# A decoder layer: another order within a tile, and the last batch's heads moved by products instead of through DRAM

## What was changed

In stage one VectorE does the sum with x and its statistics right after the second copy out of transposed probabilities, and the four row maxima at the end; ScalarE's copy of q stands before the third exponential of group 2 instead of group 1; ScalarE's copy of v waits for VectorE's sum where the sum waited for the copy. GpSimd's preparation of masks and weights begins a tile later. TensorE gets products without a reader at other places. For the last batch, `o2` doesn't go through `o_dram`: products with columns of the identity (`pick`) put numerator and denominator into banks 5 and 4, and VectorE reads them there. The `fill_in` products are gone.

```diff
...
@@ -329,22 +330,11 @@
                                  .rearrange("h (d c) -> h d c", d=DH2),
                                  k6.rearrange("p n t -> p (n t)")).then_inc(sem("k_stored"), 16)
 
-                n = due(t, 16)
-                if n == L - 1:
-                    r = n % RING
-                    sp.wait_ge(sem("o2_first_set"), n + 1)
-                    sp.dma_start(o_dram[n, 0:4:2].rearrange("hb p t -> p hb t"), o2[r][:, 0:4:2, :]
-                                 ).then_inc(sem("o_last_stored"), 16)
-
                 n = due(t, 19)
-                if n is not None:
+                if n is not None and n < L - 1:
                     r = n % RING
                     sp.wait_ge(sem("o2_ready"), n + 1)
-                    if n < L - 1:
-                        sp.dma_start(o_dram[n].rearrange("hb p t -> p hb t"), o2[r][:]).then_inc(sem(f"o_stored{r}"), 16)
-                    else:
-                        sp.dma_start(o_dram[n, 1:4:2].rearrange("hb p t -> p hb t"), o2[r][:, 1:4:2, :]
-                                     ).then_inc(sem("o_last_stored"), 16)
+                    sp.dma_start(o_dram[n].rearrange("hb p t -> p hb t"), o2[r][:]).then_inc(sem(f"o_stored{r}"), 16)
 
                 n = 0 if t == -12 else due(t, -4) or None
                 if n is not None:
...
@@ -401,8 +388,9 @@
                 for _ in range(products):
                     mm(bank[7][:, 0:width], pad[:, 0:P], pad[:, 0:width], start=True, stop=True)
 
+            pe.wait_ge(sem("consts_set"), 1)
+            keep_busy(2, 256)
             pe.wait_ge(sem("ident_loaded"), 16)
-            pe.wait_ge(sem("consts_set"), 1)
 
             def stage1(at):
                 c, a, b, y = at
@@ -419,6 +407,8 @@
                     for h in range(EH):
                         last = nc.tensor.transpose(bank[0][:, h * P:(h + 1) * P], xn1[c[1]][:, h * P:(h + 1) * P], ident[:])
                     last.then_inc(sem("xt_full"), 1)
+                    if n == 0:
+                        keep_busy(1, 256)
 
                 def scores():
 
@@ -540,10 +530,16 @@
                                   prob2[quad][:, g, s, kt * E:(kt + 1) * E], start=kt == 0, stop=kt == 1)
                 last.then_inc(sem("pv2_done"), 1)
 
-            def fill_in(products):
-
-                for _ in range(products):
-                    mm(bank[5][:, 0:E], ident[:], w_up[:, 0, 0:E], start=True, stop=True)
+            def heads_placed(n):
+
+                pe.wait_ge(sem("o2_ready"), n + 1)
+                pe.wait_ge(sem("prob2_ready"), 16 * L)
+                pe.wait_ge(sem("pick_set"), 1)
+                for part, b in ((1, 4), (0, 5)):
+                    for hb in range(4):
+                        last = mm(bank[b][32 * hb:32 * hb + 32, 0:E], pick[:, part], o2[n % RING][:, hb, :], start=True, stop=True,
+                                  skip_group_check=True)
+                    last.then_inc(sem("heads_placed"), 1)
 
             def gate_up(n, group, which):
 
...
@@ -630,6 +623,8 @@
                     for kt in range(2):
                         last = mm(bank[6][:, kt * P:(kt + 1) * P], c_in[n % RING][:, kt * P:(kt + 1) * P], wv2[:], start=True, stop=True)
                     last.then_inc(sem("v_full"), 1)
+                    if n == 0:
+                        keep_busy(3, 512)
 
                 n = due(t, 33)
                 if n is not None:
...
@@ -658,6 +651,9 @@
                     for h in range(EH):
                         last = nc.tensor.transpose(bank[7][:, h * P:(h + 1) * P], xn3[n % RING][:, h * P:(h + 1) * P], ident[:])
                     last.then_inc(sem("xt3_full"), 1)
+
+                if t == SLOTS * (L - 1) + 19:
+                    heads_placed(L - 1)
 
                 n = due(t, 27)
                 if n is not None:
@@ -688,6 +684,8 @@
                     keep_busy(1, 512)
                 elif m == 1:
                     keep_busy(3, 512)
+                elif m == 2:
+                    keep_busy(1, 512)
                 elif n in (0, 1):
                     keep_busy(4, 512)
 
@@ -745,7 +743,7 @@
                     act.wait_ge(sem("max1_done"), 4 * n + g + 1)
                     at_least(act, sem("pt1_full"), 4 * n + g - 3)
                     for h in range(4):
-                        if h == 2 and g == 1 and a:
+                        if h == 2 and g == 2 and a:
                             q_copied()
                         head = 8 * (h // 2) + 2 * g + h % 2
                         last = nc.scalar.activation(prob1[g][:, h, :], bank[2 + g][:, h * P:(h + 1) * P], ACT.Exp,
@@ -780,7 +778,7 @@
                     if n == 0:
                         act.wait_ge(sem("consts_set"), 1)
                     if y:
-                        act.wait_ge(sem("y1_full"), number(y) + 1)
+                        act.wait_ge(sem("y1_ready"), number(y) + 1)
                     act.wait_ge(sem("v1_full"), n + 1)
                     at_least(act, sem("pv1_done"), n - RING + 1)
                     for odd in range(2):
@@ -941,8 +939,6 @@
 
                     yn, yr = number(y), y[1]
                     dve.wait_ge(sem("y1_full"), yn + 1)
-                    if a:
-                        dve.wait_ge(sem("v1_set"), number(a) + 1)
                     dve.wait_ge(sem(f"x_loaded{yn % X_RING}"), 16 * (yn // X_RING + 1))
                     at_least(dve, sem(f"y_placed{yr}"), 16 * y[0])
                     v.tensor_tensor(y1[yr][:], bank[1][:, E:2 * E], x_tile[yn % X_RING][:], ALU.add).then_inc(sem("y1_ready"), 1)
@@ -952,10 +948,13 @@
                     dve.wait_ge(sem("y1_ready"), yn + 1)
                     v.bn_stats(stats2[:, yn, :], y1[y[1]][:]).then_inc(sem("stats2_set"), 1)
 
-                def moments():
+                def mean():
                     yn = number(y)
                     dve.wait_ge(sem("stats2_set"), yn + 1)
                     v.bn_aggr(mv2[:, yn, :], stats2[:, yn, :]).then_inc(sem("mv2_set"), 1)
+
+                def variance():
+                    yn = number(y)
                     dve.wait_ge(sem("mv2_set"), yn + 1)
                     v.tensor_scalar(mv2[:, yn, 1:2], mv2[:, yn, 1:2], EPS, None, ALU.add).then_inc(sem("var2_set"), 1)
 
@@ -985,37 +984,40 @@
                     ln1_stats(ahead)
                 if b:
                     turned_out(1)
+                if y:
+                    summed()
+                    stats()
+                if b:
                     bn, br = number(b), b[1]
                     dve.wait_ge(sem("prob1_ready"), 4 * bn + 4)
                     at_least(dve, sem("r1_full"), bn - RING + 1)
                     v.reciprocal(rden1_s[:], den1[br][:]).then_inc(sem("rden1_s_set"), 1)
+                if y:
+                    mean()
+                if b:
                     dve.wait_ge(sem("rden1_s_set"), bn + 1)
                     v.tensor_reduce(rden1[br].rearrange("p c (h d) -> p (c h) d", d=DH1),
                                     rden1_s[:].unsqueeze(2).unsqueeze(3).broadcast_to([P, HEADS, DH1, 1]),
                                     AX_X, ALU.max).then_inc(sem("rden1_set"), 1)
+                if ahead:
+                    ln1_mean(ahead)
+                if y:
+                    variance()
+                if ahead:
+                    ln1_var(ahead)
                 if a:
                     row_max(0)
                 if b:
                     turned_out(3)
                 if a:
-                    row_max(1)
-                if y:
-                    summed()
-                if a:
-                    row_max(2)
-                if y:
-                    stats()
-                if ahead:
-                    ln1_mean(ahead)
-                if a:
-                    row_max(3)
-                if ahead:
-                    ln1_var(ahead)
-                if y:
-                    moments()
+                    for g in range(1, 4):
+                        row_max(g)
 
             laid_out(4, TILES, stage1)
             dve.wait_ge(sem("w2_loaded"), 16 * 8)
+            dve.wait_ge(sem("ident_loaded"), 16)
+            v.tensor_copy(pick.rearrange("p q (g r) -> p q g r", g=4),
+                          ident[:].rearrange("p (g q r) -> p q g r", g=4, q=4)[:, 0:2]).then_inc(sem("pick_set"), 1)
             v.tensor_scalar(wq2[:], wq2[:], C2, None, ALU.mult)
             v.tensor_scalar(bq_col[:], bq_col[:], C2, None, ALU.mult).then_inc(sem("wq2_scaled"), 1)
             dve.wait_ge(sem("mcol_set"), 1)
...
@@ -1128,18 +1130,28 @@
                 if n is not None:
                     swiglu(n, 1)
 
+                if t == SLOTS * (L - 1) + 19:
+                    n = L - 1
+                    r = n % RING
+                    dve.wait_ge(sem("heads_placed"), 1)
+                    dve.wait_ge(sem("att2_set"), n)
+                    for half in range(2):
+                        cols = slice(half * P, (half + 1) * P)
```

(61 more changed lines are left out.)

## What the kernel has to compute

```python
    x = x + attn(layernorm(x), weight_qkv, weight_out)
    # attn: qkv = einsum('lne,fe->lnf'); 16 heads of 16; causal over l; softmax; weight_out
    x = x + xattn(layernorm(x), ctx, mask, mask, Wq, bq, Wk, bk, Wv, bv)
    #   dot = einsum('bhdt,bhds->bhts', q, k) / sqrt(8)
    #   dot = mask * dot - (1 - mask) * 1e6
    #   out = einsum('bhts,bhds->bhdt', softmax(dot) * mask, v).reshape(b, 128, t)
    x = x + ffn(layernorm(x))
    # ffn: W = (wq - 128) * s; down(silu(gate(x)) * up(x)), 256 -> 704 -> 256
```

## The kernel as it stood

| what | value |
|---|---|
| time, median of 3 | 557.4 us (557.28 to 558.59) |
| the profiled execution's own time | 561.33 us |
| its span | 559.5 us, mean granted clock 0.96 |
| busy PE / DVE / ACT / POOL | 500.5 / 394.4 / 344.7 / 198.4 us |
| busy PE and DVE in 60 to 120 us (stage one) | 52.36 and 43.64 us of 60 |
| the stores of y1 (L274), 16 of them, start at | 40.2 us (first) to 182.7 us (last) |
| L539's 16 products late in the chain | 1.06 us |
| last reciprocals (L1052 x2), then L1138, L1141 | 1.77, 0.44, 0.44 us, ending at 544.33 us |

### Profiler output for the unedited kernel

The page is one execution under the profiler, slowest core; times in us unless marked ns, Lnnn a source line. Parts: engine busy times, 40 slices in busy tenths (PEclk is TensorE's granted clock), DMA queues, the critical chain, the costliest instruction groups (busy, mean ns, idle before and its releaser), DMA issues.

```text
span 559.5 us, 12905 instructions
## 1 busy us (share of the span) xinstructions
PE 500.5 (89%) x4773; PEld 340.3 (61%) x4773; DVE 394.4 (70%) x710; ACT 344.7 (62%) x1042; POOL 198.4 (35%) x263
## 2 busy tenths in 40 slices
PE   4698888988986969769999999999999999999897
PEld 3486666766764434335666666666656666655676
DVE  4477676776776357567878897887887888776342
ACT  1577768767776224665766776676676776566621
POOL 3657657451120143133523523533452452111110
PEclk9899999999999965797999999999999999999999
DMA  5705411121031366367467447556745744610210
GB/s 155 229 4 112 96 31 29 20 37 23 12 55 42 100 154 172 79 170 189 101 164 181 127 138 184 135 137 165 188 110 146 194 106 125 143 60 30 86 57 19
DMA packets 68926, 60.20 MB, mean 108 GB/s; under 512 B 8128, under 2 KB 63232, under 8 KB 68864
## 3 DMA queue, kind: packets, MB, share of 16 engines
q1 hardware_dynamic: 68128, 57.29, 40.1%
q0 software_dynamic: 736, 2.10, 1.6%
HBM read 31.83 MB, written 25.17 MB: 102 GB/s over the span
## 4 chain that ended last, share of the span: by engine, by line
PE 40%; DMA 12%; DVE 4%; ACT 4%; issue 3%; SPq 2%; POOL 2%; ACTq 0%; DVEq 0%; POOLq 0%
PE bank L553 11%; PE bank L539 8%; PE bank L569 6%; DMA o_dram<-ints 6%; PE score L585 4%; PE bank L610 4%; DMA small<-o_dram 4%; DMA k_dram<-small 1%; ACT wide L835 1%; PE bank L678 1%; PE bank L631 1%; DVE small L1052 1%; POOL small L1300 1%; PE bank L402 1%; PE bank L686 1%
## 5 line engine op out<-in xcount | busy, mean ns | idle before, releaser
L835 ACT ACTIVATE wide<-bank 128x512 f32<-128x512 f32 x256 | 139.1, 597 | 53.9 <-PE bank L610 52.7
L1092 DVE TENSOR_REDUCE nmax<-score 128x4 f32<-128x1024 f32 x128 | 154.7, 1217 | 14.4 <-PE score L585 13.8
L539 PE MATMUL bank<-wide,va 128*16 128x256 f32 x1024 | 67.0, 392 | 4.3 <-DVE small L1109 1.2
L610 PE MATMUL bank<-qs,turned 56*128 56x256 bf16 x512 | 53.9, 278 | 3.8 <-ACT wide L835 3.2
L553 PE MATMUL bank<-small,w_gate 128*128 128x128 f32 x352 | 50.4, 286 | 5.2 <-DVE mid L1032 2.9
L585 PE MATMUL score<-turned,qs 56*128 56x256 bf16 x512 | 53.9, 292 | 0.9 <-DMA qs<-q_dram 0.7
L553 PEld LDWEIGHTS bank<-small,w_gate 128*128 128x128 f32 x352 | 42.6, 191 | 15.6 <-ACT small L824 6.7
L1029 DVE SCALAR_TENSOR_TENSOR small<-small,bank 128x256 f32<-128x256 f32 x44 | 18.3, 416 | 45.0 <-ACT small L804 45.0
L553 PE MATMUL bank<-small,w_up 128*128 128x128 f32 x352 | 47.9, 279 | 0.0
L569 PE MATMUL bank<-w_down,mid 128*128 128x256 f32 x168 | 46.4, 398 | 1.3 <-DVE mid L1032 1.2
L751 ACT ACTIVATE small<-score,nmax 128x128 f32<-128x128 f32 x128 | 45.7, 370 | 1.6 <-DVE nmax L938 1.6
(11 more groups left out here) (148 smaller groups left out, 1005.2 us busy)
## 6 DMA issues: line engine op xcount, KB each, us to landing
o_dram<-ints SPq DMA_DIRECT2D x15, 512.0 KB, 5.5
turned<-k_dram SPq DMA_DIRECT2D x32, 224.0 KB
qs<-q_dram SPq DMA_DIRECT2D x32, 224.0 KB
k_dram<-small SPq DMA_DIRECT2D x16, 384.0 KB, 3.7
q_dram<-small SPq DMA_DIRECT2D x16, 384.0 KB, 3.4
small<-o_dram SPq DMA_DIRECT2D x32, 128.0 KB, 2.9
wide<-in_x SPq DMA_DIRECT2D x16, 128.0 KB
x_all<-small SPq DMA_DIRECT2D x16, 128.0 KB
```

The source lines that it names most:

```text
L539: last = mm(bank[6][32 * g:32 * g + 2 * DH2, s * E:(s + 1) * E], va[n % RING][:, kt, 8 * s + 4 * quad + g, :], prob2[quad][:, g, s, kt * E ...
L610: last = mm(bank[4 + s][:, kt * E:(kt + 1) * E], ks[r][rows, k, kt * P:(kt + 1) * P], qs[r][rows, k, :], start=True, stop=True)
L835: nc.scalar.activation(prob2[quad][:, k % 4, s, :], bank[4 + s][:], ACT.Exp).then_inc(sem("prob2_ready"), 1)
L1092: v.tensor_reduce(nmax2[r].rearrange("p (s k a) -> p k s a", s=2, k=SLOTS)[:, k], score[k % 2].rearrange("p s (a t) -> p s a t", a=2), AX_ ...
```

## Measured

The edit saved 6.0% of the run time.

| | before | after |
|---|---|---|
| time, median | 558.0 us (557.28 to 560.99, 4 runs) | 525.84 us (521.98 to 527.04, 4 runs) |
| span of the profiled execution | 559.5 us | 525.2 us |

The ratio is 0.9402, with a 95% interval of 0.9342 to 0.9463. The kernel is 32.2 us faster: 18 were forecast, and the time is 3.2 us under the range's lower end.

A forecast was written before the change was run, and what follows sets the result against it. The prediction took a loop of waits between engines to bound attention one's tile, and TensorE's own order afterwards. Its terms gave 557.4 - 10.5 - 3.5 - 2 - 2 = 539.4; it forecast 539.5 us, range 529 to 549.

The forecast's parts named there:

- the steady tile of attention one: Attention one's tile: sum and statistics into VectorE's idle time and a later q copy save 0.7 us over 15 steps, 10.5 us.
- TensorE alone allows about 8.3: Attention one's tile: TensorE busy 52.36 of 60 us, steps of 9.5 us, so its work alone allows about 8.3 us.
- GpSimd's early work: Early tiles: mask parts hold up the second tile's normalisation; starting them one tile later gains 3.5 us.
- The start of attention two: Start of attention two, clock 0.50: four more wide products may keep the clock up; 2 us gain, uncertain either way.
- The doubt that the prediction voiced: Start of attention two: the loads and the chain q, k, store, reload stay, so the 2 us are uncertain.
- The end: Kernel's end: store and reload go, eight products come, batch 14's FFN still precedes the last transposes; 2 us gain.
- The forecast's way to slower: Tile already TensorE's, later q copy delays scores, low clock lasts another 15 us: ends near 563 us; slower 0.04.

## Looking back

### Why the prediction was right in direction and too small

**Main cause: the steady tile of attention one went from 10.21 to 8.25 us, 1.96 us in each of 13 periods, 25.5 of the 34.3 us by which the profiled executions differ.** The prediction took 0.7 us over 15 steps, 10.5 us. It had the mechanism, and that TensorE's own order would bound the tile afterwards: in the old order ScalarE stopped 2.06 us in each tile for VectorE to write `k_wide`, VectorE wrote it late because small statistics stood between and behind the row maxima, and earlier VectorE had idled 1.39 us. (It put the q copy two groups of exponentials later; it moves by one, four exponentials.) The runs show both halves at work. With ScalarE's q copy moved alone the period was 8.96 us and the kernel took 541.06 us; with VectorE's order and the swapped wait for ScalarE's copy of v alone they were 9.13 and 545.19 us.

**The step that failed is the size of that term, and its period first.** The prediction divided the time between the first and the last store of attention one by 15 and got 9.5 us a tile. But the last two intervals, the pipeline's emptying, are 6.82 and 3.03 us; all others are within 0.12 us of 10.21. So the room was 10.21 less TensorE's own time, not 9.5 less that time. Then it took 0.7 of the 1.2 us that its own numbers left, as if only part of the room could be used. More than all of it was used, 1.96 us: TensorE's products fill the steady tiles without a wait (60.00 of 60 us), and only a weight load still waits for VectorE, 0.3 us a tile.

**The floor, "TensorE alone allows about 8.3", came out close by luck.** It was a share of busy time applied to the wrong period; with 10.21 us the same share, 52.36 of 60, gives 8.91 us, and the tile runs in 8.25. Busy time is the time that a row covers, and rows cover short pauses too: one stretch of the tile, from the transposes of the normalised input to those of the denominators' reciprocals, took 2.08 us before and 1.51 after with the same products, and only 0.20 us of the difference stood as a wait. So busy time is no floor while there are waits. The Trainium skill, "Perfetto Trace Analysis", section "Identifying the Most-Contended Engine", warns that matmul busy time does not tell well how near TensorE is to its peak, because pipelined instructions look smaller in the trace. The caution holds here, but the error has the other sign: 8.91 us were counted as busy and the tile takes 8.25. What shows the floor best is a run: two more products in each tile lengthened the new period by 0.87 us, and in the old order left 10.21 us as it was; with no product waiting in the new order, that leaves little but TensorE's own work. It also explains why the halves, 1.25 and 1.08 us alone, give 1.96 and not 2.33 together.

**GpSimd's early work: 3.5 us forecast, 5.7 found.** The reason held, though for the third tile and not the second that the prediction named: its normalisation stood behind a wait for the mask's loads and six mask operations. The stall was read from one window of 10 us and its length guessed; in GpSimd's timeline the normalisation operation of 1.22 us moves from 23.62 to 14.28 us. The changed kernel with that order undone alone wrote `k_wide` the third time 5.45 us later and took 531.89 us, 6.05 more.

**The start of attention two: 2 us forecast, none found.** The clock stays near 0.5 for 20 us or more, and from the last write of `k_wide` to the last copy of `o2` both kernels take 370.5 us. With the four added products removed the kernel took 525.65 us, the same: they held the clock at 1.00 from 170 to 180 us, where it was 0.66 without them, and it was lower with them in the 20 us that followed. As six kernels with parts of the change or added products took 368.1 to 373.5 us for the same stretch, a gain or loss of a few us there would not show in one trace. The doubt that the prediction voiced, that loads and the chain through DRAM stay, fits this, but what holds that stretch was not isolated.

**The end: 2 us forecast, 3.2 found.** It was right that the gain is not the 5 us by which x2 comes sooner, since TensorE has batch 14's FFN to do first: in the chain after it runs without a stop right up to the last transposes. That FFN was put at 9.5 us and took 8.14 (505.58 to 513.72); the eight products were put at 0.7 and took 1.07, as the 16 records of 1.06 us from which the 0.7 was taken were already eight f32 products. From the last copy of `o2` to the end it took 24.1 to 24.5 us in four kernels with the store and reload of the last batch's heads, and 21.3 to 21.4 in four without; no run took the end's edits apart.

The forecast's way to slower, a q copy that delays the scores, did not occur: the copy's move alone made the kernel 3.3% faster.

### What to carry to other kernels

Take the period of a software pipeline from two neighbouring repeats of one instruction, never from first to last over a count, and look at whether every engine is idle somewhere in it: then a loop of waits binds, and reordering small work into the idle time can give back all of the distance to the fullest engine. To test an engine, put known extra work on it: if the period stays, it isn't the bound; if the period grows by just that, either it is or a loop of waits runs through that place, and whether the engine still waits anywhere tells the two apart. And on an engine that serves two stages, work for the later stage that waits for a DMA belongs behind what the next tile needs.

### What the hardware showed that I had not expected

- An f32 product of 128x256 stands in the profile as two records and costs 0.43 us: two more of them raised a period by 0.87 us. The Trainium skill, "FP8 and Floating Point Precision", section "TensorE Precision Notes", says that true FP32 takes four passes through the array; by that 4 x 256 columns at 2.4 GHz are an estimated 0.427 us, and this measurement agrees.
- The order of two operations on GpSimd decided TensorE's clock far away: in the five kernels with the mask work ahead of the tile's normalisation the granted clock from 20 to 30 us was 0.66 (0.83 in one of them), with TensorE busy 5.50 to 6.11 us of the 10; in the three with it behind, 1.00 and 9.71 to 9.77 us.
- Steady tiles repeat to 0.01 us, so a change of 0.1 us a tile is seen in one trace, while medians of whole runs moved by several us between sets (the kernel before took 558.0, 559.73 and 561.29 us).
